# Causal attention on one core: diagonal chunks shared by two query groups, value products in batches of eight

## The chip, the core and the metric

One core of a Trainium2 chip. The metric is the time of one execution in device microseconds; 4098.67 us is the median of three runs (4098.40 to 4099.44). PE is TensorE (matmuls and transposes), DVE is VectorE, ACT is ScalarE, POOL is GpSimd, SP issues the DMAs.

## The reference, cut to what matters

A layer norm, then a causal attention with 16 heads of width 16 over 4 sequences of 2048 tokens, and a mixture-of-experts feed-forward on the same normalised input; both are added to `x`. The change touches the attention only. For each of 64 pairs of sequence and head:

```python
scores = relu(q @ k.T) * R_hat[None]             # R_hat: a decay by distance, one table per head
scores = where(causal, -inf, scores)             # keys behind the query are masked
attn   = softmax(scores / sqrt(16), axis=-1)
ctx    = attn @ val
```

## The kernel before

The program has three blocks one after the other: a small table, the feed-forward with the projections of q, k and v, and from about 1669 us on the attention (`attention`, L502), in which everything below happens.

**Units.** A unit `u` is one sequence and head; there are 64. Its 2048 queries are 16 tiles of 128; four tiles make a quad `q` (0 to 3), and a tile's place in its quad is `r`. Tile `t = 4q + r` has `t + 1` key blocks of 128, so a unit has 136 blocks. The quads come in the order 3, 0, 2, 1 (`order`, L545).

**Scores.** A slot is a piece of one tile's scores of at most 1024 keys: tiles 0 to 7 have one, tiles 8 to 15 two, 24 in a unit. `score` (L855) on PE multiplies q by k into PSUM; two slots fit there (two banks each), so slot `s` waits until DVE has read slot `s - 2` (semaphore `scaled`). DVE's `scale` (L789 and on, instruction on L800) multiplies by the decay, writes to the tile's row in SBUF (`rows`) and takes the running maximum (`row_max`, a short second instruction). `less_max` (L809) subtracts the maximum from the whole row. DVE's order is: scale slot `s`, then `less_max` of the tile that ended with slot `s - 1`. So the last tile's `less_max` stands behind the scale of the next slot. POOL then masks the diagonal block (L734).

**Chunks.** A chunk is what one exponential reads: up to four blocks of 128 queries by 128 keys, one key block `k` for the tiles `r` of a quad that have it. `transposed` (L869, instruction L877) brings the chunk's blocks through PE into a PSUM bank (three banks in a ring), ACT exponentiates it into one of eight buffers `probs` (L745), and `output` (L883, instruction L892) multiplies by the values: a block's product has 32 columns of the array and goes to strip `r` of 32 PSUM partitions, so blocks of different `r` can stand side by side in the array. A block is two matmul instructions there. Each quad has four diagonal key blocks: the first is whole, the second has three blocks, and the last two (two blocks and one, of which two belong to `r = 3`) share a chunk (L555). That makes 36 chunks a unit, 2304 in all, four a unit with two blocks on one strip.

**Order of the work on PE.** It is written out ahead. For each chunk `c`: its transposes, then the scores that a planner (L597 to L609) places there, then, every fourth chunk, the products of four chunks, which end two chunks back (`BATCH, LAG_P = 4, 2`, L577; `batch_after`). The planner keeps scores `LEAD = 76` key blocks ahead of the transposes, provided that the row to be overwritten has been transposed. After a unit's last products come four transposes (fold, L900), and in 12 of the units also two groups of transposes and two of projections (L907, L918), with an addition on DVE for each (L827). ACT copies the two halves of the accumulator out (L754).

Of the kernel before, what the change touches and what calls it, by code (L numbers as in the profile page):

```python
# [8 lines left out]
ACT = mybir.ActivationFunctionType  # L9

P = 128
# [8 lines left out]
G = 512  # L20
# [478 lines left out]
NTOP = 32  # L499


def attention(nc, q_parts, k_parts, v_dram, y_dram, table, wo, ident, out):  # L502

    ctx = ExitStack()
    with ctx:  # L505
# [22 lines left out]
        ACC = 4 + NTB  # L528
# [13 lines left out]
        inv_done, normed = sem("inv_done"), sem("normed")  # L542
        projected = sem("projected")

        order = [q for i in range(NQ // 2) for q in (NQ - 1 - i, i)]  # L545
        tiles, slots, chunks = [], [], []
        for u in range(NU):
            for q in order:
                for r in range(QUAD):
                    t = QUAD * q + r  # L550
                    slots += [(len(tiles), k, min(SLOT, (t + 1) * P - k)) for k in range(0, (t + 1) * P, SLOT)]
                    tiles.append((u, q, r))
                t0 = QUAD * q
                blocks = [[(k, r) for r in range(QUAD) if k <= t0 + r] for k in range(t0 + QUAD)]
                chunks += [(u, q, b) for b in blocks[:-2] + [blocks[-2] + blocks[-1]]]  # L555
        NS, NC = len(slots), len(chunks)
        tile_at = {uqr: n for n, uqr in enumerate(tiles)}
# [5 lines left out]
        chunk_at = {(u, q, k): c for c, (u, q, blocks) in enumerate(chunks) for k, r in blocks}  # L563
        last_of_quad = {(u, q): c for c, (u, q, blocks) in enumerate(chunks)}
# [5 lines left out]
        def row_free(s):  # L570
            n, k0, kn = slots[s]
            u, q, r = tiles[n]
            return chunk_at[u - 1, q, (k0 + kn) // P - 1] if u else -1

        freed = [max([-1] + [row_free(x) for x in range(max(0, s - 8), s)]) for s in range(NS)]

        BATCH, LAG_P, LAG_E, LAG_F = 4, 2, 1, 4  # L577
        LEAD = 76
        batch_after = {c: range(c - LAG_P - BATCH + 1, c - LAG_P + 1) for c in range(BATCH - 1 + LAG_P, NC, BATCH)}
        batch_after[NC - 1] = range(max(max(ks) for ks in batch_after.values()) + 1, NC) if NC - 1 not in batch_after else range(min(batch_after[NC - 1]), NC)  # L580
        output_at = {k: c for c, ks in batch_after.items() for k in ks}
        evac_after, fold_after, ctx_after, proj_after = {}, {}, {}, {}
        for u in range(NU):
            for half in range(2):
                c = output_at[last_of_quad[u, order[2 * half + 1]]]
                evac_after.setdefault(min(c + LAG_E, NC - 1), []).append((u, half))
            fold_after.setdefault(min(c + LAG_F, NC - 1), []).append(u)
        evacs_before = {c: sum(output_at[last_of_quad[u, order[2 * half + 1]]] < c for u in range(NU) for half in range(2)) for c in batch_after}
# [8 lines left out]
        slots_after, made = {-1: []}, 0  # L597
        while key_blocks[made] <= LEAD:
            slots_after[-1].append(made)
            made += 1  # L600
        made_at = {-1: made}
        t_blocks = 0
        for c in range(NC):
            slots_after[c] = []
            while made < NS and key_blocks[made] <= t_blocks + LEAD and row_free(made - 2) < c:
                slots_after[c].append(made)
                made += 1
# [32 lines left out]
        def bank_of(kind, i):  # L640
            return ps[:, 4 + ring_at[kind, i] % NTB, :]
# [7 lines left out]
        LOADS = 5  # L649
# [88 lines left out]
        def _(act_e):  # L738
            def read(kind, i, dst, src, func, scale=1.0):
                act_e.wait_ge(t_psum, ring_at[kind, i] + 1)  # L740
                nc.scalar.activation(dst, src, func, scale=scale).then_inc(t_read, 1)  # L741

            def exponent(c):
                m = len(chunks[c][2])
                if c >= NPROB:  # L745
                    act_e.wait_ge(pv_done, c - NPROB + 1)
                read("chunk", c, probs[c % NPROB][:, 0:m * P], bank_of("chunk", c)[:, 0:m * P], ACT.Exp, SM_SCALE)

            def accumulated(u, half):
                q0, q1 = sorted(order[2 * half:2 * half + 2])  # L750
                if u >= 2 and half == 0:
                    act_e.wait_ge(t_psum, ring_at["fold", u - 2] + 1)
                act_e.wait_ge(pv_done, max(batch_after[output_at[last_of_quad[u, order[2 * half + 1]]]]) + 1)
# [94 lines left out]
        def _(pe):  # L848
            mm = nc.tensor.matmul
            pe.wait_ge(consts, 2)  # L850

            def score(s, i):
                n, k0, kn = slots[s]
                u, q, r = tiles[n]
                t, k = QUAD * q + r, k0 + i * G  # L855
                wd = min(G, kn - i * G)
                if i == 0:
                    if s == first_slot[u]:
                        pe.wait_ge(qk_in[u % 2], 16 * LOADS * (u // 2 + 1))
                    if s >= 2:  # L860
                        pe.wait_ge(scaled, s - 1)
                ins = mm(ps[:, 2 * (s % 2) + i, 0:wd], qx[u % 2][:, t * P:(t + 1) * P], kx[u % 2][:, k:k + wd], start=True, stop=True)  # L862
                if (i + 1) * G >= kn:
                    ins.then_inc(s_psum, 1)

            def transposed(c):
                u, q, blocks = chunks[c]
                n = tile_at[u, q, QUAD - 1]
                if blocks[0][0] == 0:  # L869
                    pe.wait_ge(row_done, n + 1)  # L870
                if blocks[-1][0] >= QUAD * q:
                    pe.wait_ge(diag_done, n + 1)
                wait_for_bank(pe, "chunk", c)
                pieces = [(s, i) for s in slots_after[c] for i in range((slots[s][2] + G - 1) // G)]
                bank = bank_of("chunk", c)
                for i, (k, r) in enumerate(blocks):
                    last = nc.tensor.transpose(bank[:, i * P:(i + 1) * P], rows[q][:, r, k * P:(k + 1) * P], ident[:])  # L877
                    if i + 1 == len(blocks):
                        last.then_inc(t_psum, 1)
                for s, i in pieces:  # L880
                    score(s, i)

            def output(c):  # L883
                u, q, blocks = chunks[c]
                if blocks[0][0] == 0:
                    if c == first_chunk[u]:
                        pe.wait_ge(vx_done, u + 1)
# [3 lines left out]
                for i, (k, r) in enumerate(blocks):  # L891
# [30 lines left out]
            for s in slots_after[-1]:  # L922
                for i in range((slots[s][2] + G - 1) // G):
                    score(s, i)
            for c in range(NC):
                transposed(c)
                for k in batch_after.get(c, ()):
# [114 lines left out]
```

## Time and profile before

| | us |
|---|---|
| median of three runs | 4098.67 |
| the profiled execution | 4097.44 |
| its span, first to last instruction | 4095.7 |
| PE busy in the span | 3916.2 |
| DVE busy | 2800.9 |
| ACT busy | 1690.9 |
| POOL busy | 842.9 |

The profile is of one execution. A busy share over the whole span mixes the feed-forward, in which PE is the only full engine, with the attention. What the change can do is read in the attention, and there in one unit, since units repeat to a hundredth of a microsecond. Matmuls are pipelined and their ends are modelled: the time that a group of matmuls takes is read from its start to the start of the next.

### The profile page before, as it was taken

To read this page: it belongs to the slowest core of one execution; us is meant where nothing else is said; L and a number is where in the kernel's file an instruction comes from. 1 tells how busy PE (TensorE), PEld (TensorE's weight loads), DVE (VectorE), ACT (ScalarE), POOL (GpSimd) and SP (SyncE) were. 2 spreads that over 40 slices of the span, in tenths; PEclk is the share of its full clock that TensorE was granted. 3 is DMA by queue.
4 is the path that set the end of the run, shared out by engine and by line. 5 is a ranking of instruction groups with operands and counts; after the bars stand their busy time and mean duration, and the time that the engine had idled before them with its cause. 6 is when DMAs were issued, how large, how long until landed. Compare 5 with 4: busy or idle time off the path is not lost. (4 is left out here: it accounts for less than half of the span.)

```text
span 4095.7 us, 88280 instructions
## 1 busy us (share of the span) xinstructions
PE 3916.2 (96%) x34048; PEld 2660.4 (65%) x34048; DVE 2800.9 (68%) x5593; ACT 1690.9 (41%) x3217; POOL 842.9 (21%) x1486
## 2 busy tenths in 40 slices
PE   5999999999999999699999999999999999999998
PEld 2555555555555555477777777777777777777777
DVE  3444444444444443499999988889888889888886
ACT  2222222222222221155555555555555555555554
POOL 1333333333333333011111111111111111111110
PEclk9999999999999999799999999999999999999999
DMA  3100100110100000321222212222222223222221
GB/s 97 32 31 31 31 31 31 31 31 31 31 31 31 31 26 26 118 59 52 62 63 63 60 59 71 68 66 80 61 74 70 60 70 84 62 64 64 74 70 36
DMA packets 111171, 221.11 MB, mean 54 GB/s; under 512 B 8160, under 2 KB 85472, under 8 KB 102624
## 3 DMA queue, kind: packets, MB, share of 16 engines
q1 hardware_dynamic: 106672, 210.29, 17.5%
q8 instruction: 245, 4.01, 0.4%
q10 hardware_dynamic: 4144, 5.91, 0.4%
q14 instruction: 110, 0.90, 0.1%
HBM read 165.70 MB, written 50.47 MB: 53 GB/s over the span
## 5 line engine op out<-in xcount | busy, mean ns | idle before, releaser
L741 ACT ACTIVATE probs<-ps_attn 128x512 f32<-128x512 f32 (+1 forms) x2304 | 1244.8, 573 | 1022.3 <-PE ps_attn L877 996.5
L877 PE MATMUL ps_attn<-ident,rows 128*128 128x128 f32 x8704 | 1222.6, 276 | 0.2 <-ACT probs L741 0.2
L877 PEld LDWEIGHTS ps_attn<-ident,rows 128*128 128x128 f32 x8704 | 984.0, 141 | 225.0 <-issue 90.0
L800 DVE CUSTOM_DVE_ANT_0 rows<-ps_attn,factor 128x1024 f32<-128x1024 f32 (+7 forms) x1024 | 1006.2, 983 | 170.1 <-PE ps_attn L862 164.4
L862 PE MATMUL ps_attn<-kx,qx 128*128 128x512 bf16 (+3 forms) x2560 | 714.2, 350 | 125.2 <-DVE row_max L800 94.7
L809 DVE TENSOR_SCALAR rows<-rows,row_max 128x1664 f32<-128x1664 f32 (+15 forms) x1024 | 800.2, 782 | 0.0
L734 POOL TENSOR_SCALAR_AFFINE_SELECT rows<-rows 128x128 f32<-128x128 f32 x1024 | 299.7, 293 | 2033.3 <-DVE rows L809 2033.3
L892 PE MATMUL ps_attn<-probs,vx 128*32 128x128 f32 x17408 | 677.3, 276 | 0.0
L892 PEld LDWEIGHTS ps_attn<-probs,vx 128*32 128x32 f32 x17408 | 522.5, 109 | 174.3 <-issue 173.3
L369 DVE TENSOR_TENSOR act<-ps,silu_w 128x512 f32<-128x512 f32 x256 | 175.1, 689 | 641.1 <-POOL silu_w L185 641.1
L185 POOL TENSOR_TENSOR silu_w<-silu,weightT 128x512 f32<-128x512 f32 x256 | 338.4, 1322 | 1075.6 <-ACT silu L254 1075.6
L800 DVE CUSTOM_DVE_ANT_0 rows<-ps_attn,factor,row_max 128x640 f32<-128x640 f32 (+7 forms) x512 | 416.5, 814 | 89.4 <-PE ps_attn L862 88.5
L254 ACT ACTIVATE silu<-ps 128x512 f32<-128x512 f32 x256 | 152.9, 597 | 649.3 <-PE ps L443 501.2
L862 PEld LDWEIGHTS ps_attn<-kx,qx 128*128 128x128 bf16 x2560 | 235.8, 98 | 208.4 <-DVE row_max L800 160.1
L443 PE MATMUL ps<-loraT,b_sb 128*128 128x512 f32 x512 | 261.4, 592 | 0.0
L442 PE MATMUL ps<-xnT,wg_sb 128*128 128x512 f32 x512 | 242.2, 596 | 5.5 <-DVE b_sb L359 5.5
L447 PE MATMUL ps<-loraT,b_sb 128*128 128x512 f32 x512 | 240.8, 593 | 1.2 <-DVE act L369 1.2
L442 PE MATMUL ps<-xnT,wu_sb 128*128 128x512 f32 x512 | 240.6, 592 | 0.0
L464 PE MATMUL ps<-wd_sb,both 128*128 128x256 f32 x1024 | 231.4, 379 | 0.0
L456 PE MATMUL ps<-act,a_sb 128*128 128x512 f32 x512 | 222.3, 592 | 0.0
L464 PEld LDWEIGHTS ps<-wd_sb,both 128*128 128x128 f32 x1024 | 194.6, 190 | 33.3 <-issue 7.6
L194 POOL TENSOR_TENSOR both<-act 128x512 f32<-128x512 f32 x128 | 184.0, 1443 | 27.5 <-DVE act L369 27.5
(97 smaller groups left out, 2328.5 us busy)
## 6 DMA issues: line engine op xcount, KB each, us to landing
factor<-table SPq DMA_DIRECT2D x64, 1024.0 KB, 19.2
qx<-q_parts SPq DMA_DIRECT2D x64, 384.0 KB
kx<-k_parts SPq DMA_DIRECT2D x128, 192.0 KB
q_parts<-parts SPq DMA_DIRECT2D x96, 128.0 KB
k_parts<-parts SPq DMA_DIRECT2D x96, 128.0 KB
x_sb<-x SPq DMA_DIRECT2D x16, 512.0 KB, 3.9
v_dram<-v_sb SPq DMA_DIRECT2D x16, 512.0 KB, 3.8
y_dram<-y_sb SPq DMA_DIRECT2D x16, 512.0 KB, 2.9
```

The lines of the kernel that those rows point to most:

```text
L185: nc.gpsimd.tensor_tensor(silu_w[:, n % 3, :], silu[:, n % 3, :], weightT[i][:, s, :], ALU.mult).then_inc(silu_w_done, 1)
L442: mm(out, w[:, d, cols], xnT[i][:, d, :], start=(d == 0), stop=False)
L443: last = mm(out, b[:, cols], loraT[i][:, 0, a, :], start=False, stop=True)
L447: last = mm(out, b[:, cols], loraT[i][:, 1, a, :], start=False, stop=True, skip_group_check=True)
L464: mm(out, both[:, f, tile], wd_sb[:, f, :], start=(f == 0), stop=False)
L734: nc.gpsimd.affine_select(out=diag, in_=diag, compare_op=ALU.is_ge, fill=MASKED, base=0, pattern=[[-1, P]], channel_multiplier=1).then_inc ...
L741: nc.scalar.activation(dst, src, func, scale=scale).then_inc(t_read, 1)
L800: nc.vector.tensor_tensor_reduce(out=rows[q][:, r, k0:k0 + kn], in0=ps[:, 2 * (s % 2):2 * (s % 2) + 2, :].rearrange("p a b -> p (a b)")[:, ...
L809: nc.vector.tensor_scalar(row, row, 0.0, top[:, s % NTOP:s % NTOP + 1], ALU.max, ALU.subtract).then_inc(row_done, 1)
L862: ins = mm(ps[:, 2 * (s % 2) + i, 0:wd], qx[u % 2][:, t * P:(t + 1) * P], kx[u % 2][:, k:k + wd], start=True, stop=True)
L877: last = nc.tensor.transpose(bank[:, i * P:(i + 1) * P], rows[q][:, r, k * P:(k + 1) * P], ident[:])
L892: last = mm(ps[r * QW:(r + 1) * QW, ACC, q * P:(q + 1) * P], vx[u % 2][:, k, :], probs[c % NPROB][:, i * P:(i + 1) * P], start=(k == 0), s ...
```

## The change

Quads 3 and 0 make one half of a unit, quads 2 and 1 the other. The diagonal blocks behind the first are put together across the two quads of a half: where the long quad has `r` from `i` up, the short one fills the rest, with its strips mirrored (`strip`). Every chunk then has four blocks on four strips: 34 chunks a unit, 2176 in all. The products come in batches of eight chunks (`NPROB` 12 buffers). The planner counts progress in two parts, 0.625 of it by chunks and 0.375 by chunks whose products are done, with `LEAD = 84`. The scores of a chunk stand behind its transposes, as before. ACT's copy behind the fold becomes two instructions, one of which reads the mirrored strips.

```diff
-NPROB = 8
+NPROB = 12
...
-        order = [q for i in range(NQ // 2) for q in (NQ - 1 - i, i)]
+        NH = NQ // 2
+        pairs = [(NQ - 1 - i, i) for i in range(NH)]
+        strip = lambda q, r: r if q >= NH else QUAD - 1 - r
...
-                blocks = [[(k, r) for r in range(QUAD) if k <= t0 + r] for k in range(t0 + QUAD)]
-                chunks += [(u, q, b) for b in blocks[:-2] + [blocks[-2] + blocks[-1]]]
+                    chunks += [(u, half, [(q, r, k) for r in range(QUAD)]) for k in range(QUAD * q + 1)]
+                chunks += [(u, half, [(q, r, QUAD * q + i) for q, i in zip(pair, (i, QUAD - i)) for r in range(i, QUAD)]) for i in range(1, QUAD)]
...
-        BATCH, LAG_P, LAG_E, LAG_F = 4, 2, 1, 4
-        LEAD = 76
+        BATCH, LAG_P, LAG_E, LAG_F = 8, 2, 1, 4
+        LEAD, T_SHARE = 84, 0.625
...
-            while made < NS and key_blocks[made] <= t_blocks + LEAD and row_free(made - 2) < c:
-                slots_after[c].append(made)
-                made += 1
-            t_blocks += len(chunks[c][2])
+            slots_after[c] = next_slots(c, QUAD * (T_SHARE * (c + 1) + (1 - T_SHARE) * outputs))
+            for k in batch_after.get(c, ()):
+                outputs += 1
...
-                read("fold", u, o_t[u % 2][:].rearrange("p t c -> p (t c)"), bank_of("fold", u), ACT.Copy)
+                nc.scalar.activation(o[:, 0:NH], bank[:, 0:NH, ::-1, :], ACT.Copy)
+                nc.scalar.activation(o[:, NH:NQ], bank[:, NH:NQ], ACT.Copy).then_inc(t_read, 1)
...
-                for i, (k, r) in enumerate(blocks):
-                    last = mm(ps[r * QW:(r + 1) * QW, ACC, q * P:(q + 1) * P], vx[u % 2][:, k, :], probs[c % NPROB][:, i * P:(i + 1) * P],
-                              start=(k == 0), stop=(k == QUAD * q + r))
+                for q, r, k in blocks:
+                    a = strip(q, r)
+                    last = mm(ps[a * QW:(a + 1) * QW, ACC, q * P:(q + 1) * P], vx[u % 2][:, k, :], probs[c % NPROB][:, a * P:(a + 1) * P],
+                              start=(k == 0 and q >= NH), stop=(k == QUAD * q + r), skip_group_check=(q < NH))
```

`next_slots(c, progress)` takes slots while the key blocks made are at most `progress + LEAD` and the row of the slot two back has been transposed by chunk `c`.

## Rows read from the trace of the kernel before

**Rows 1.** The page: span, and each engine's busy time.
```profile
span 4095.7 us, 88280 instructions
PE 3916.2 (96%) x34048; PEld 2660.4 (65%) x34048; DVE 2800.9 (68%) x5593; ACT 1690.9 (41%) x3217; POOL 842.9 (21%) x1486
```

**Rows 2.** Fold to fold: length; busy PE, PEld, DVE, ACT, POOL; clock; DMA; GB/s.
```profile
2332.00:2368.63 36.63, 35.13 (x460) 27.46 (x456) 33.21 (x68) 20.72 (x40) 5.09 (x18) 1.00 0.19 59
2368.63:2408.22 39.59, 38.53 (x477) 30.44 (x473) 33.83 (x68) 20.83 (x40) 4.96 (x17) 1.00 0.18 55
2408.22:2444.40 36.18, 34.69 (x457) 27.02 (x453) 32.77 (x67) 20.23 (x39) 5.02 (x17) 1.00 0.30 89
```

**Rows 3.** Waits in the plain unit, 2408.22 to 2444.40: total, times, longest.
```profile
DVE rows L800 <- PE ps_attn L862: 3.3, 6, 0.8
...
PE ps_attn L862 <- DVE row_max L800: 1.5, 3, 0.8
```

**Rows 4.** The timeline of PE: start, length, instructions.
```profile
2402.84 0.61 PE L862 MATMUL ps_attn<-kx,qx 128*128 128x512 bf16 x2 [0.17 <-DVE row_max L800]
2403.37 1.30 PE L892 MATMUL ps_attn<-probs,vx 128*32 128x128 f32 x28
2404.60 1.09 PE L877 MATMUL ps_attn<-ident,rows 128*128 128x128 f32 x8
...
2406.95 0.33 PE L862 MATMUL ps_attn<-kx,qx 128*128 128x384 bf16 x1
2407.20 1.08 PE L892 MATMUL ps_attn<-probs,vx 128*32 128x128 f32 x32
2408.22 0.66 PE L900 MATMUL ps_attn<-ident,o_parts 128*128 128x128 f32 x4
2408.71 0.60 PE L877 MATMUL ps_attn<-ident,rows 128*128 128x128 f32 x4
2409.14 0.59 PE L862 MATMUL ps_attn<-kx,qx 128*128 128x512 bf16 x2
2409.58 1.04 PE L877 MATMUL ps_attn<-ident,rows 128*128 128x128 f32 x8
2410.45 0.38 PE L862 MATMUL ps_attn<-kx,qx 128*128 128x512 bf16 x1
...
2420.86 0.43 PE L862 MATMUL ps_attn<-kx,qx 128*128 128x512 bf16 x2
```

**Rows 5.** The timeline of DVE in the same stretch.
```profile
2402.70 0.08 DVE L800 DVE_READ_ACCUMULATOR2_ANT row_max<- 128x1 f32 x1
...
2409.78 1.22 DVE L800 CUSTOM_DVE_ANT_0 rows<-ps_attn,factor 128x1024 f32<-128x1024 f32 x1 [0.82 <-PE ps_attn L862]
2410.93 0.08 DVE L800 DVE_READ_ACCUMULATOR2_ANT row_max<- 128x1 f32 x1
...
2421.47 0.88 DVE L800 CUSTOM_DVE_ANT_0 rows<-ps_attn,factor,row_max 128x640 f32<-128x640 f32 x1 [0.39 <-PE ps_attn L862]
```

**Rows 6.** By line and shape, 1560 to 4040 us: count, busy, mean ns, idle before.
```profile
L741 ACT ACTIVATE probs<-ps_attn 128x512 f32<-128x512 f32 x1767 | 1004.5, 597 | 686.7 <-PE ps_attn L877 675.8 <-PE ps_attn L892 0.5 <-issue 0.2
...
L800 DVE CUSTOM_DVE_ANT_0 rows<-ps_attn,factor 128x1024 f32<-128x1024 f32 x573 | 700.0, 1222 | 159.5 <-PE ps_attn L862 154.0
...
L809 DVE TENSOR_SCALAR rows<-rows,row_max 128x2048 f32<-128x2048 f32 x64 | 82.0, 1281 | 0.0
L800 DVE CUSTOM_DVE_ANT_0 rows<-ps_attn,factor,row_max 128x1024 f32<-128x1024 f32 x64 | 81.8, 1278 | 0.8
```

**Rows 7.** Groups by line: the projections and their additions.
```profile
L918 PE MATMUL ps_attn<-wo_sb,ctxT 128*128 128x256 f32 x256 | 59.9, 380 | 0.0
...
L827 DVE TENSOR_TENSOR y<-ps_attn,y 128x512 f32<-128x512 f32 x32 | 21.9, 688 | 29.6 <-PE ps_attn L918 23.6 <-DMA y<-y_dram 6.0
```

**Rows 8.** Stretches at the attention's start, columns as in the second group.
```profile
1706.00:1710.00 4.00, 1.72 (x4) 0.45 (x5) 4.00 (x12) 0.00 (x0) 0.92 (x4) 0.50 0.71 208
...
1718.00:1722.00 4.00, 4.00 (x57) 3.21 (x56) 3.54 (x8) 2.29 (x4) 0.56 (x2) 1.00 0.89 302
```

More of the change, by code:

```diff
@@ L543, in attention @@
         projected = sem("projected")
-        order = [q for i in range(NQ // 2) for q in (NQ - 1 - i, i)]
+        NH = NQ // 2
+        pairs = [(NQ - 1 - i, i) for i in range(NH)]
+        strip = lambda q, r: r if q >= NH else QUAD - 1 - r
         tiles, slots, chunks = [], [], []
         for u in range(NU):
[L548 to L553, printed above, removed]
-                blocks = [[(k, r) for r in range(QUAD) if k <= t0 + r] for k in range(t0 + QUAD)]
-                chunks += [(u, q, b) for b in blocks[:-2] + [blocks[-2] + blocks[-1]]]
+            for half, pair in enumerate(pairs):
+                for q in pair:
+                    for r in range(QUAD):
+                        t = QUAD * q + r
+                        slots += [(len(tiles), k, min(SLOT, (t + 1) * P - k)) for k in range(0, (t + 1) * P, SLOT)]
+                        tiles.append((u, q, r))
+                    chunks += [(u, half, [(q, r, k) for r in range(QUAD)]) for k in range(QUAD * q + 1)]
+                chunks += [(u, half, [(q, r, QUAD * q + i) for q, i in zip(pair, (i, QUAD - i)) for r in range(i, QUAD)]) for i in range(1, QUAD)]
         NS, NC = len(slots), len(chunks)
+        assert all(sorted(strip(q, r) for q, r, k in blocks) == list(range(QUAD)) for u, half, blocks in chunks)
         tile_at = {uqr: n for n, uqr in enumerate(tiles)}
@@ L562, in attention @@
         last_chunk = [c - 1 for c in first_chunk[1:] + [NC]]
-        chunk_at = {(u, q, k): c for c, (u, q, blocks) in enumerate(chunks) for k, r in blocks}
-        last_of_quad = {(u, q): c for c, (u, q, blocks) in enumerate(chunks)}
+        chunk_at = {(u, *block): c for c, (u, half, blocks) in enumerate(chunks) for block in blocks}
+        last_of_half = {(u, half): c for c, (u, half, blocks) in enumerate(chunks)}
         ends_tile = lambda s: s + 1 == NS or slots[s + 1][0] != slots[s][0]
@@ L584, in attention @@
             for half in range(2):
-                c = output_at[last_of_quad[u, order[2 * half + 1]]]
+                c = output_at[last_of_half[u, half]]
                 evac_after.setdefault(min(c + LAG_E, NC - 1), []).append((u, half))
             fold_after.setdefault(min(c + LAG_F, NC - 1), []).append(u)
-        evacs_before = {c: sum(output_at[last_of_quad[u, order[2 * half + 1]]] < c for u in range(NU) for half in range(2)) for c in batch_after}
+        evacs_before = {c: sum(output_at[last_of_half[u, half]] < c for u in range(NU) for half in range(2)) for c in batch_after}
         for b in range(B):
@@ L595, in attention, with next_slots @@
                     proj_after.setdefault(min(c + 19 + 8 * half, NC - 1), []).append((b, g, half))
-        slots_after, made = {-1: []}, 0
-        while key_blocks[made] <= LEAD:
-            slots_after[-1].append(made)
-            made += 1
-        made_at = {-1: made}
-        t_blocks = 0
-        for c in range(NC):
-            slots_after[c] = []
-            while made < NS and key_blocks[made] <= t_blocks + LEAD and row_free(made - 2) < c:
-                slots_after[c].append(made)
-                made += 1
-            t_blocks += len(chunks[c][2])
+        made, made_at = 0, {}
+        def next_slots(c, progress):
+            nonlocal made
+            first = made
+            while made < NS and (key_blocks[made] <= progress + LEAD or c == NC - 1) and (made < 2 or row_free(made - 2) <= c):
+                made += 1
+            return range(first, made)
+        slots_first, slots_after = next_slots(-1, 0), {}
+        outputs = 0
+        for c in range(NC):
+            slots_after[c] = next_slots(c, QUAD * (T_SHARE * (c + 1) + (1 - T_SHARE) * outputs))
+            for k in batch_after.get(c, ()):
+                outputs += 1
             made_at[c] = made
@@ L743, in exponent @@
             def exponent(c):
-                m = len(chunks[c][2])
                 if c >= NPROB:
                     act_e.wait_ge(pv_done, c - NPROB + 1)
-                read("chunk", c, probs[c % NPROB][:, 0:m * P], bank_of("chunk", c)[:, 0:m * P], ACT.Exp, SM_SCALE)
+                read("chunk", c, probs[c % NPROB][:], bank_of("chunk", c), ACT.Exp, SM_SCALE)
             def accumulated(u, half):
-                q0, q1 = sorted(order[2 * half:2 * half + 2])
+                q1, q0 = pairs[half]
                 if u >= 2 and half == 0:
                     act_e.wait_ge(t_psum, ring_at["fold", u - 2] + 1)
-                act_e.wait_ge(pv_done, max(batch_after[output_at[last_of_quad[u, order[2 * half + 1]]]]) + 1)
+                act_e.wait_ge(pv_done, max(batch_after[output_at[last_of_half[u, half]]]) + 1)
                 nc.scalar.activation(o_parts[u % 2][:, q0:q1 + 1:q1 - q0, :], ps[:, ACC, :].rearrange("p (q c) -> p q c", c=P)[:, q0:q1 + 1:q1 - q0, :],
@@ L850, in _, with scores @@
             pe.wait_ge(consts, 2)
-            def score(s, i):
+            def scores(s):
                 n, k0, kn = slots[s]
                 u, q, r = tiles[n]
[L855 to L864, printed above, removed]
@@ L866, in transposed @@
-            def transposed(c):
[L867 to L872, printed above, removed]
-                wait_for_bank(pe, "chunk", c)
-                pieces = [(s, i) for s in slots_after[c] for i in range((slots[s][2] + G - 1) // G)]
-                bank = bank_of("chunk", c)
-                for i, (k, r) in enumerate(blocks):
[L877 to L881, printed above, removed]
+                if s == first_slot[u]:
+                    pe.wait_ge(qk_in[u % 2], 16 * LOADS * (u // 2 + 1))
@@ new lines, in scores @@
+                if s >= 2:
+                    pe.wait_ge(scaled, s - 1)
+                at = (QUAD * q + r) * P
+                for i, k in enumerate(range(k0, k0 + kn, G)):
+                    wd = min(G, k0 + kn - k)
+                    last = mm(ps[:, 2 * (s % 2) + i, 0:wd], qx[u % 2][:, at:at + P], kx[u % 2][:, k:k + wd], start=True, stop=True)
+                last.then_inc(s_psum, 1)
+            def transposed(c):
+                u, half, blocks = chunks[c]
+                for q in sorted({q for q, r, k in blocks}):
+                    n = tile_at[u, q, QUAD - 1]
+                    if blocks[0][2] == 0:
+                        pe.wait_ge(row_done, n + 1)
+                    if blocks[-1][2] >= QUAD * q:
+                        pe.wait_ge(diag_done, n + 1)
+                wait_for_bank(pe, "chunk", c)
+                for q, r, k in blocks:
+                    at = strip(q, r) * P
+                    last = nc.tensor.transpose(bank_of("chunk", c)[:, at:at + P], rows[q][:, r, k * P:(k + 1) * P], ident[:])
+                last.then_inc(t_psum, 1)
@@ L883, in output @@
             def output(c):
[L884 to L887, printed above, removed]
+                u, half, blocks = chunks[c]
+                if c == first_chunk[u]:
+                    pe.wait_ge(vx_done, u + 1)
                 if c == min(batch_after[output_at[c]]) and evacs_before[output_at[c]]:
@@ L890, in output @@
                 pe.wait_ge(t_read, read_count["chunk", c])
[L891 to L893 removed]
+                for q, r, k in blocks:
+                    a = strip(q, r)
+                    last = mm(ps[a * QW:(a + 1) * QW, ACC, q * P:(q + 1) * P], vx[u % 2][:, k, :], probs[c % NPROB][:, a * P:(a + 1) * P],
+                              start=(k == 0 and q >= NH), stop=(k == QUAD * q + r), skip_group_check=(q < NH))
                 last.then_inc(pv_done, 1)
@@ L920, in project @@
                 last.then_inc(t_psum, 1)
-            for s in slots_after[-1]:
-                for i in range((slots[s][2] + G - 1) // G):
-                    score(s, i)
+            for s in slots_first:
+                scores(s)
             for c in range(NC):
                 transposed(c)
+                for s in slots_after[c]:
+                    scores(s)
                 for k in batch_after.get(c, ()):
```

4 lines of the change are left out of this document (3 added, 1 removed).

## The prediction

> **What bounds the kernel now.** I read the page first: PE is busy for 96% of the span and no other engine for more than 68% [rows 1]. That says nothing of the attention yet, so I cut the trace from fold to fold. A plain unit takes 36.18 us, with PE busy for 34.69 and DVE for 32.77 of it [rows 2]. So PE is ahead of DVE by 6% only, and the waits of one unit show both directions: DVE waits for scores six times, 3.3 us in all, and PE waits for DVE three times, 1.5 us [rows 3]. ACT (20.23 us) and POOL (5.02 us) are far off [rows 2]. Two engines are near full, and only two score slots stand between them. Of the 64 units, the first and the last apart, 62 run like this; with 12 of them go projections, which add 0.44 and 3.40 us in two neighbouring stretches [rows 2].
>
> **What PE saves.** From the timeline [rows 4]: eight transposes after scores start at 2409.58 and the next instruction at 2410.45, so a chunk of four costs 0.437 us. A batch of 32 value products takes 1.02 us to the next start (2407.20 to 2408.22). One of 28, with a chunk that has two blocks on one strip, takes 1.23 (2403.37 to 2404.60): fewer instructions, more time. So the time goes by rounds of four blocks abreast, about 0.219 us each. Around it, 384 columns of scores take 0.25 us before a batch instead of 0.16 (384/512 of the 0.216 us that half of a 1024 slot takes, 2409.14 to 2409.58), and the first four transposes behind it 0.49 instead of 0.437. From 2406.95 to 2408.71 are 1.76 us; less 0.163 and 0.437 that leaves 1.16, of which four rounds are 0.875: a batch costs 0.286 us whatever is in it.
> Before, a unit has 36 chunks + 4 extra rounds = 40 rounds and 9 batches: 40 x 0.2187 + 9 x 0.286 = 11.32 us. After, 34 rounds and 4.25 batches: 7.44 + 1.22 = 8.65 us. **PE saves 2.67 us a unit**, half from rounds and half from batches; over 62 units that is 166 us. Transposes (136 blocks) and scores stay as they are. PE's own work falls to about 31.5 us, below DVE's.
>
> **What DVE allows.** DVE's work is not touched. Counted from start to start it is 32.16 us a unit: its 32.77 us count the tail of an instruction ahead of each stall, some 0.07 us, as a full scale shows (1222 ns long, 1.15 from 2409.78 to 2410.93) [rows 5, 6]. So the unit will take 32.16 us plus what DVE waits for PE, which is 4.0 us now. The batch decides that. While it runs there are no scores, and it grows from 1.16 us to 8 x 0.2187 + 0.286 = 2.04 us. I walked this through for the 17 batches after which the pattern repeats (four units), taking the slots behind each chunk from the new planner's rule and these rules from rows:
> - a score slot costs PE 0.432 us for 1024 keys and in proportion for less [rows 4];
> - DVE can start 0.64 us after a 1024 slot's start, so 0.21 after its end (2409.14 to 2409.78), and 0.34 after the end of a tile's second piece (2420.86 to 2421.47, 640 keys) [rows 4, 5];
> - PE can start a slot 0.14 us after the end of the scale two back (2402.70 to 2402.84) [rows 4, 5];
> - a scale of 1024 keys takes 1.15 us, as a second piece 1.20, and the pass behind it 1.20 us for 2048 keys, each 0.07 below its mean; shorter ones less, by the rows of their own shapes in the same view [rows 6].
>
> One batch as a sample, behind chunk 41 of the pattern, time 0 at its start. DVE then still has 0.28 us of one scale, a full scale (1.15) and a pass of 0.86, until 2.29. PE: batch until 2.04, transposes until 2.48, scores of 512 keys until 2.69, ready at 3.03. DVE waits 0.74 us. In the rest of that cycle PE waits 0.87 us for DVE, since behind a batch the planner places two or three slots and PSUM holds two. The batches cost DVE, from chunk 25 on: 0.57, 1.13, 0.74, 1.15, 0.36, 0.85, 1.69, 0.75, 0.76, 0.38, 2.03, 0.48, 0.08, 0.81, 0.82, 1.41, 0.68: 14.69 us, mean 0.86. **A unit is then 32.16 + 14.69 / 4 = 35.83 us, 0.36 less than 36.19**; 62 x 0.36 = 22 us. Of PE's 2.67 us, 2.3 go into waiting for `row_max`.
>
> **The smaller edits.** In projection units PE's 3.84 us now meet waits of PE, but their two additions add 2 x 0.69 us to DVE [rows 7]. The gain lies between 0 and 3.84 - 1.38 = 2.46 us in each of 12, so 0 to 30 us; I take 10, since a projection of 1.7 us sits in one cycle whose PE waits are about 1 us and partly elsewhere. The first unit and the tail, where no scores are left and PE alone bounds, give about 1 us. Exponentials fall from 2304 to 2176, all of 512 columns at 0.60 us [rows 6]: eight, 4.8 us, fit into the 6.4 us of a cycle (35.83 / 4.25 = 8.43) without its batch. The fold's copy in two instructions adds at most 0.4 us to ACT in a unit, hidden by its 16 us of slack; without that slack it would cost 0.4 a unit. Mirrored strips have no row. Four abreast cost what they cost now, so nothing, if the array doesn't care which quad a strip is of; at worst each shared chunk takes a round more, 6 x 0.219 = 1.3 us a unit. Twelve buffers instead of eight hold what a batch of eight needs, so no wait on `pv_done`; were there one, ACT's slack would take it. The long quad's diagonal blocks are now transposed behind the short quad's, so their rows come free later, but the slots that overwrite them follow four chunks or more behind: no wait. DMAs are the same.
>
> **Sum.** 22 + 10 + 1 = 33 us from the profiled execution's 4097.4 us (its span of 4095.7 and 1.7 around it) gives 4064.4; the median of the runs stood 1.2 us above that execution, so **4065 us**.
>
> **The rivals.**
> - *PE stays the bound, and all 166 us land.* For it: PE is the engine that is 96% busy. Against it: DVE would have to wait 33.5 - 32.2 = 1.3 us a unit, 0.3 a batch, in place of 0.86, and a batch with the transposes and scores behind it (2.04 + 0.44 + 0.43 + 0.21 = 3.1 us) is longer than what two slots hold in most cycles. 4098.7 - 166 = 3932 us; half of it would be near 3985.
> - *Slower: DVE starves more than I count.* The place is the dead time from the last slot before a batch to the first one behind it. Each 0.1 us more there costs 0.1 x 4.25 x 62 = 26 us; from 0.13 us a batch on, the change loses. At 0.2 us (a late exponential at the batch's end, or a bank of the ring that is not free behind it) it is 4065 + 53 = 4118 us. Against it: the exponentials have 1.6 us a cycle to spare.
> - *The shared chunks are not four abreast.* Then each batch is longer by 6 x 0.219 / 4.25 = 0.31 us, all of it dead time: 4065 + 81 = 4146 us. The two blocks on one strip, 1.23 against 1.02 us [rows 4], are what this looks like.
> - *The clock.* While PE waited for DVE at the start of the attention (busy 1.72 of 4 us) the granted clock was 0.50, that is 1.2 GHz; it was 1.00 once PE was busy throughout [rows 8]. The change makes PE wait about 4 us a unit, in places 2 us at a time, where it waits 1.5 now [rows 3]. If a twentieth of the 2290 us ran at the lower level, PE's 31.5 us of a unit would be 63 there: 114 x (63 / 35.8 - 1) = 87 us, 4152 us. Against it: the units of now, with their waits, are at 1.00 [rows 2]. The Trainium skill has a rule that speaks for this rival ("TensorE: Matmul & The Clock Gate", section "A second HAM failure mode: psum-queue depth-cycling"): short idle stretches of PE between groups of matmuls that cycle through PSUM banks can let the clock gate fall back again and again. By that rule the change would lose; in the plain units the trace does not show it.
> - *No change:* the low end of my own case, where the walk is off by 0.35 us in 36.
>
> **How the numbers follow.** The coupled case has 0.65; its own range is 4030 to 4100, from 30 us for the projections to a walk that is off by 1%. Rival one has 0.13, two 0.10, three and four 0.04 each, nothing at all 0.04. The range for 8 in 10 takes in most of rival two and the half-way case of rival one: 3985 to 4125; left out are the full gain and the two lengthy losses. A measurement of this kernel can tell 0.2%, 8 us, from no change. Faster by more: 0.57 of the coupled case and 0.13 = 0.70. Within: 0.06 + 0.03 = 0.09. Slower: 0.02 + 0.10 + 0.08 + 0.01 = 0.21.
>
> **What would show it.** Right: fold to fold 35.8 us, DVE still busy for 32.8 of it; DVE's waits on scores about 3.7 us, in four or five long ones right behind batches; PE's waits on `row_max` near 4 us; 64 value products in 1.9 us to the next start; 34 exponentials a unit. Wrong: a batch of 64 that takes over 2.0 us, PE idle on ACT, a granted clock below 1.00, or DVE's waits behind batches well off 0.86 us on average. The weakest step is the walk, since 1% of it is the whole gain.

## The result and the profile after

The changed kernel takes 4119.43 us (median of five runs, 4117.85 to 4121.75) against 4098.99 us: a ratio of 1.0049, interval 1.0034 to 1.0064. It is slower by 20 us, where 4065 was forecast. The page of the changed kernel, its span and the busy time of each engine:

```profile
span 4117.6 us, 87053 instructions
...
PE 3783.8 (92%) x33777; PEld 2604.6 (63%) x34048; DVE 2786.4 (68%) x5593; ACT 1654.4 (40%) x3153; POOL 843.1 (20%) x1486
```

PE is busy for 132 us less than in [rows 1] and the span is 22 us longer: what PE saves, and more, it now waits. (Some matmul records are missing, as the two counts of PE and PEld show, so the 92% is a little low.) ACT has 64 instructions fewer: 128 exponentials fewer and 64 copies more.

The work of PE now repeats after 17 batches, four units, so the window to compare with is four units long. It begins and ends at the same batch; columns as in [rows 2]. Behind it stand four plain units of the kernel before:

```profile
2778.56:2923.91 145.35, 129.85 (x1792) 104.23 (x1808) 130.22 (x265) 78.57 (x153) 20.10 (x68) 1.00 0.30 80
```

```profile
1789.20:1933.96 144.76, 138.77 (x1813) 108.12 (x1809) 131.10 (x265) 80.89 (x156) 20.09 (x68) 1.00 0.19 60
```

That is 36.34 us a unit, where the kernel before has 36.19 and the prediction 35.83. DVE's busy time per unit is 32.56, as before to 1%. The waits in the changed kernel's window (total, times, longest):

```profile
DVE rows L806 <- PE ps_attn L868: 13.6, 13, 2.0
PE ps_attn L868 <- DVE row_max L806: 13.1, 20, 1.9
...
PE ps_attn L882 <- POOL rows L738: 1.4, 1, 1.4
DVE rows L806 <- remote: 1.3, 2, 0.7
```

The last two lines are waits of the same kind under another name. In front of each, the record of one of the slot's matmuls is missing, so the view names another releaser; the timelines show the slot there. In the four units before:

```profile
DVE rows L800 <- PE ps_attn L862: 13.4, 24, 0.8
...
PE ps_attn L862 <- DVE row_max L800: 6.0, 12, 0.8
```

DVE loses about as much as ever (14.9 us against 13.4), but in few long waits; PE's waits have more than doubled. The timeline of PE shows one cycle, from a batch to the next:

```profile
2830.09 1.96 PE L894 MATMUL ps_attn<-probs,vx 128*32 128x128 f32 x64
2831.98 0.66 PE L882 MATMUL ps_attn<-ident,rows 128*128 128x128 f32 x4
2832.47 0.76 PE L868 MATMUL ps_attn<-kx,qx 128*128 128x384 bf16 x2
2833.66 0.39 PE L868 MATMUL ps_attn<-kx,qx 128*128 128x512 bf16 x1 [0.43 <-DVE row_max L806]
2833.88 0.60 PE L882 MATMUL ps_attn<-ident,rows 128*128 128x128 f32 x4
2834.80 0.45 PE L868 MATMUL ps_attn<-kx,qx 128*128 128x512 bf16 x2 [0.32 <-DVE row_max L806]
2835.08 1.04 PE L882 MATMUL ps_attn<-ident,rows 128*128 128x128 f32 x8
2836.34 0.50 PE L868 MATMUL ps_attn<-kx,qx 128*128 128x512 bf16 x2 [0.21 <-DVE row_max L806]
2836.67 0.60 PE L902 MATMUL ps_attn<-ident,o_parts 128*128 128x128 f32 x4
2837.11 1.69 PE L882 MATMUL ps_attn<-ident,rows 128*128 128x128 f32 x12
2838.64 0.54 PE L868 MATMUL ps_attn<-kx,qx 128*128 128x512 bf16 x2
2839.02 0.60 PE L882 MATMUL ps_attn<-ident,rows 128*128 128x128 f32 x4
2839.55 1.95 PE L894 MATMUL ps_attn<-probs,vx 128*32 128x128 f32 x64
```

And DVE's, of its instructions before and behind the waits at these two batches, with the first instruction behind two other batches around them:

```profile
2807.88 1.22 DVE L806 CUSTOM_DVE_ANT_0 rows<-ps_attn,factor 128x1024 f32<-128x1024 f32 x1 [1.64 <-PE ps_attn L868]
...
2830.48 0.89 DVE L815 TENSOR_SCALAR rows<-rows,row_max 128x1280 f32<-128x1280 f32 x1
2832.97 0.62 DVE L806 CUSTOM_DVE_ANT_0 rows<-ps_attn,factor,row_max 128x384 f32<-128x384 f32 x1 [1.61 <-PE ps_attn L868]
...
2840.23 0.62 DVE L815 TENSOR_SCALAR rows<-rows,row_max 128x768 f32<-128x768 f32 x1
2842.56 1.23 DVE L806 CUSTOM_DVE_ANT_0 rows<-ps_attn,factor 128x1024 f32<-128x1024 f32 x1 [1.71 <-PE ps_attn L868]
...
2909.86 0.82 DVE L806 CUSTOM_DVE_ANT_0 rows<-ps_attn,factor 128x640 f32<-128x640 f32 x1 [1.99 <-PE ps_attn L868]
```

To be seen: the batch of 64 products takes 1.89 us to the next start, as forecast. DVE runs dry behind it, 1.61 us. Then three slots stand behind the first chunk's transposes. PE stops in front of the third, and again in front of the next two, 0.96 us in all, because the two places in PSUM are still unread. The transposes queued behind those slots wait too, though the views show hardly any wait of theirs for DVE. They come late: from 2836.67 to 2838.64 PE does sixteen in a row (four of the fold, twelve of chunks), no scores among them, and reaches the next batch with DVE short of work. That costs DVE the next 1.71 us.

The granted clock fell five times in the changed attention while scores were made, for some 3.5 us each; in the kernel before it did not fall between the attention's start and its last 2 us. PE's timeline at one fall, and at the same place four units later, where it did not fall:

```profile
2035.09 0.22 PE L868 MATMUL ps_attn<-kx,qx 128*128 128x128 bf16 x1
2037.17 0.28 PE L868 MATMUL ps_attn<-kx,qx 128*128 128x256 bf16 x1 [1.86 <-DVE row_max L806]
...
2039.32 1.91 PE L882 MATMUL ps_attn<-ident,rows 128*128 128x128 f32 x8
2041.03 1.06 PE L868 MATMUL ps_attn<-kx,qx 128*128 128x512 bf16 x2
2042.02 1.21 PE L894 MATMUL ps_attn<-probs,vx 128*32 128x128 f32 x36
...
2184.21 0.28 PE L868 MATMUL ps_attn<-kx,qx 128*128 128x256 bf16 x1 [1.87 <-DVE row_max L806]
...
2186.19 1.04 PE L882 MATMUL ps_attn<-ident,rows 128*128 128x128 f32 x8
2187.06 0.59 PE L868 MATMUL ps_attn<-kx,qx 128*128 128x512 bf16 x2
2187.58 1.96 PE L894 MATMUL ps_attn<-probs,vx 128*32 128x128 f32 x64
```

The stretches around the fall, columns as in [rows 2]:

```profile
2034.00:2038.50 4.50, 2.63 (x23) 2.13 (x21) 4.50 (x9) 2.13 (x5) 0.29 (x1) 1.00 0.13 53
2038.50:2042.00 3.50, 3.08 (x11) 2.05 (x11) 2.24 (x10) 1.88 (x4) 1.17 (x4) 0.53 0.16 61
2042.00:2046.00 4.00, 3.95 (x80) 3.38 (x80) 2.82 (x6) 1.00 (x2) 0.29 (x1) 0.99 0.00 0
```

From the slot behind the long wait to the batch are 4.85 us (2037.17 to 2042.02) instead of 3.37: 1.5 us a fall, 7 us for five. At 0.53, nearly all of the stretch ran at the lower level, 1.2 GHz; PE had stood for 1.86 us just before.

### The profile page after: what moved, and what is told of

Same layout as the page of the kernel before. It is cut to its first block and busy times, and to the rows that moved or that the text cites. A ratio compares the mean times of both kernels' runs of the same rounds, so it can differ in the third digit from the quotient of the medians.

```text
span 4117.6 us, 87053 instructions
## 1 busy us (share of the span) xinstructions
PE 3783.8 (92%) x33777; PEld 2604.6 (63%) x34048; DVE 2786.4 (68%) x5593; ACT 1654.4 (40%) x3153; POOL 843.1 (20%) x1486
## 5 line engine op out<-in xcount | busy, mean ns | idle before, releaser
L745 ACT ACTIVATE probs<-ps_attn 128x512 f32<-128x512 f32 x2176 | 1191.7, 599 | 1120.9 <-PE ps_attn L882 1113.2
L882 PE MATMUL ps_attn<-ident,rows 128*128 128x128 f32 x8704 | 1178.8, 276 | 28.4 <-POOL rows L738 22.9
L882 PEld LDWEIGHTS ps_attn<-ident,rows 128*128 128x128 f32 x8704 | 994.4, 141 | 190.9 <-issue 52.9
L868 PE MATMUL ps_attn<-kx,qx 128*128 128x512 bf16 (+3 forms) x2289 | 635.9, 349 | 250.9 <-DVE row_max L806 206.3
L894 PE MATMUL ps_attn<-probs,vx 128*32 128x128 f32 x17408 | 532.3, 274 | 0.0
L894 PEld LDWEIGHTS ps_attn<-probs,vx 128*32 128x32 f32 x17408 | 459.1, 110 | 72.2 <-issue 71.6
L868 PEld LDWEIGHTS ps_attn<-kx,qx 128*128 128x128 bf16 x2560 | 220.3, 98 | 425.4 <-DVE row_max L806 344.6
```

The costliest lines, as they stand in the source:

```text
L868: last = mm(ps[:, 2 * (s % 2) + i, 0:wd], qx[u % 2][:, at:at + P], kx[u % 2][:, k:k + wd], start=True, stop=True)
L882: last = nc.tensor.transpose(bank_of("chunk", c)[:, at:at + P], rows[q][:, r, k * P:(k + 1) * P], ident[:])
L894: last = mm(ps[a * QW:(a + 1) * QW, ACC, q * P:(q + 1) * P], vx[u % 2][:, k, :], probs[c % NPROB][:, a * P:(a + 1) * P], start=(k == 0 and ...
```

## The experiments

Each of 12 kernels has its profile. The times are medians of four executions (the three kernels with a lighter DVE ran once each), and the kernel before stood at 4098.81 to 4099.45 us beside them. Two theories run through what was expected. By the gap theory, DVE's loss comes from the dead time at a batch, from the last slot ahead of it to the first one behind it. By the bunching theory, the slots that the planner crowds behind a batch make PE stand, since only two fit.

### The parts alone

The change has three parts that can be had apart: shared chunks, batches of eight, and the planner's new placement (`T_SHARE`, `LEAD`). Batches of eight in the kernel before:

```diff
-        BATCH, LAG_P, LAG_E, LAG_F = 4, 2, 1, 4
+        BATCH, LAG_P, LAG_E, LAG_F = 8, 2, 1, 4
...
-NPROB = 8
+NPROB = 12
```

> The kernel before with batches of eight (and twelve buffers), nothing shared, its own planner. Gap theory: PE saves 1.3 us a unit, but a batch is 2.2 us long and DVE starves: slower than the changed kernel, 4130 to 4190 us. If PE's own work counted: 62 x 1.3 = 80 us less than before, near 4018 us.

Measured: 4119.59 us, ratio 1.0046 [1.0029, 1.0063]. Slower, so the batch alone loses, though it takes 4.5 x 0.286 = 1.3 us of work a unit from PE; but less slow than the gap theory had it. Two plain units there:

```profile
1860.24:1932.99 72.75, 66.99 (x896) 54.83 (x904) 65.10 (x134) 40.20 (x78) 10.05 (x35) 1.00 0.21 60
```

A unit is 36.38 us, 0.19 more than before, so the saved work is gone even where the clock is full. The granted clock also fell eleven times while scores were made; at the 1.5 us that a fall costs in the changed kernel, that is an estimated 16 of the 20 us lost.

The changed kernel with batches of four (and its own placement):

```diff
-        BATCH, LAG_P, LAG_E, LAG_F = 8, 2, 1, 4
+        BATCH, LAG_P, LAG_E, LAG_F = 4, 2, 1, 4
```

> The changed kernel with batches of four chunks instead of eight; shared chunks, planner and buffers stay. Gap theory (the long batch leaves DVE without scores, and that eats PE's saving): a batch is 1.16 us instead of 2.04, PE's work 32.7 us a unit, so a unit takes 34.6 to 35.3 us, 4005 to 4060 us in all, and no fall of the granted clock inside the attention. Sharing theory (rows that come free later and the masks of two quads awaited at once are what costs): still at or above 4099 us.

Measured: 4002.26 us, ratio 0.9763 [0.9747, 0.9780], a little better than expected. Batches of eight cost the changed kernel 117 us.

The changed kernel with batches of eight, but the scores placed evenly again:

```diff
-        LEAD, T_SHARE = 84, 0.625
+        LEAD, T_SHARE = 76, 1.0
```

> The changed kernel with the planner of before in effect: LEAD 76 and a share of 1.0, so scores go by chunks alone and no longer gather behind the batches. Gap theory: the first slot behind a batch comes up to two chunks later, the gap grows by some 0.2 to 0.4 us a batch: 4150 to 4220 us. If instead the bunching is what makes PE wait (three slots behind a batch, room for two), it is faster: 4060 to 4100 us.

Measured: 4019.02 us, ratio 0.9804 [0.9787, 0.9820]. This is where my theory at that time fell: I held that only the dead time at a batch matters, so that scores close behind it must help. The opposite is true, by 100 us, and more than the other theory's range allowed. Four units, columns as in [rows 2], and the two waits in them:

```profile
1877.46:2017.59 140.13, 129.59 (x1810) 104.22 (x1809) 130.08 (x265) 79.46 (x153) 20.26 (x68) 1.00 0.23 62
```

```profile
PE ps_attn L868 <- DVE row_max L806: 10.2, 18, 1.4
DVE rows L806 <- PE ps_attn L868: 9.9, 14, 1.5
```

PE's and DVE's busy times are those of the changed kernel to 0.3 us; 5.2 us of waits are gone, on both engines at once. PE's timeline behind a batch there:

```profile
1886.32 1.95 PE L894 MATMUL ps_attn<-probs,vx 128*32 128x128 f32 x64
1888.21 0.66 PE L882 MATMUL ps_attn<-ident,rows 128*128 128x128 f32 x4
1888.70 0.59 PE L868 MATMUL ps_attn<-kx,qx 128*128 128x512 bf16 x2
1889.13 1.04 PE L882 MATMUL ps_attn<-ident,rows 128*128 128x128 f32 x8
1890.00 0.27 PE L868 MATMUL ps_attn<-kx,qx 128*128 128x256 bf16 x1
1890.62 0.61 PE L868 MATMUL ps_attn<-kx,qx 128*128 128x512 bf16 x2 [0.35 <-DVE row_max L806]
```

PE gets through a whole chunk's transposes before it stands in front of a slot, and waits 0.35 us and in the rest of that cycle 0.20, where the cycle shown of the changed kernel has 0.96. These are two different cycles of the 17; the fair comparison is the sum over four units, 10.2 us against 13.1 and the 1.4 under another name.

Of the two numbers in that edit, one alone:

```diff
-        LEAD, T_SHARE = 84, 0.625
+        LEAD, T_SHARE = 84, 1.0
```

> The changed kernel with only the share set to 1.0 and the lead left at 84. Theory one (the bunching behind the batch): the placement is as even as with lead 76, only eight key blocks earlier, so the same time as there, 4010 to 4030 us. Theory two (the longer lead is what hurts, since rows are to be overwritten earlier): 4090 to 4120.

Measured: 4041.50 us, ratio 0.9861 [0.9845, 0.9878]. The share alone brings 78 of the 100 us, the lead the other 22, which were not expected by the theory that the bunching is all. The split is not clean. Counted from the plans, the scores are on average 78 key blocks ahead of the transposes in the changed kernel, 80 with the pair 76 and 1.0, and 88 with 84 and 1.0: setting the share alone also moves them ahead. What a longer lead costs there stays open; the 100 us is the step at nearly the same mean lead.

The shared chunks with an even placement and the batches of before (both edits above at once, `BATCH` 4 and `LEAD, T_SHARE` 76, 1.0):

> The shared chunks alone: batches of four, and the scores placed evenly as the kernel before places them (lead 76, no part of the progress counted by products). Theory one (what made the changed kernel lose is the placement of scores: behind a batch of eight it puts 1.74 slots of keys into one chunk, and PE, which works in order, stands in front of the third piece until DVE has read the first): with batches of four it puts 1.0 there, which two score slots hold, so taking the bunching away is worth little: 3980 to 4005 us, against the 4002 of the kernel with batches of four and the changed placement. Theory two (scores directly behind a batch shorten DVE's dead time, and the bunching pays where two slots hold it): without them DVE waits longer behind most batches, 4010 to 4040.

Measured: 3973.28 us, ratio 0.9693 [0.9677, 0.9709]: 125.5 us faster than before, and faster than both theories' ranges. Four units and their waits:

```profile
1863.50:2000.30 136.80, 132.16 (x1811) 103.19 (x1810) 130.13 (x265) 80.22 (x152) 20.23 (x68) 1.00 0.22 63
```

```profile
DVE rows L806 <- PE ps_attn L868: 6.2, 16, 0.6
...
PE ps_attn L868 <- DVE row_max L806: 4.6, 8, 0.9
```

A unit is 34.20 us. PE does more than in the changed kernel (132.2 us against 129.85) and the kernel is 146 us faster.

| chunks | batch | scores placed | us |
|---|---|---|---|
| as before | 4 | evenly | 4098.8 |
| as before | 8 | evenly | 4119.6 |
| shared | 4 | evenly | 3973.3 |
| shared | 4 | as changed | 4002.3 |
| shared | 8 | evenly | 4019.0 |
| shared | 8 | as changed (the change) | 4119.4 |

"Evenly" is not quite one placement. The changed planner counts chunk `c` as done when it places the scores behind it, the planner of before does not. So with the same `LEAD` of 76 the rows with shared chunks have their scores four key blocks, one chunk, further ahead than the first two rows. The shared chunks at exactly the lead of before were not run, nor was a longer lead in the kernel before, so 125.5 us is the price of both together. An estimate: the prediction's rules for its walk, stepped through by a short program (below), give 34.9 us a unit at the lead of before in place of 34.2, which would make some 40 of the 125.5 us the lead's.

### The dead time at a batch

In the chunk behind a batch, scores ahead of the transposes:

```diff
-                transposed(c)
-                for s in slots_after[c]:
-                    scores(s)
+                early = c - 1 in batch_after
+                if early:
+                    for s in slots_after[c]:
+                        scores(s)
+                transposed(c)
+                for s in () if early else slots_after[c]:
+                    scores(s)
```

> The changed kernel, but in the chunk behind a batch the scores stand ahead of the four transposes. Nothing is saved on any engine; the gap without scores is 0.44 us shorter at each batch. Gap theory: 0.4 x 4.25 x 62 = 105 us less if all of it lands, so 4010 to 4075 us. Clock theory (the falls of the granted clock are the loss): those cost 8 us in all, so at most 4111 to 4120 us.

Measured: 4039.83 us, ratio 0.9856 [0.9839, 0.9872], in the middle of what was expected.

DVE's subtraction of the last tile before a batch directly behind its own scale, so that its work lies in front of the dead time:

```diff
+            before_batch = {made_at[c] - 1 for c in batch_after if made_at[c] < NS and ends_tile(made_at[c] - 1)}
...
-                if s and ends_tile(s - 1):
+                if s and ends_tile(s - 1) and s - 1 not in before_batch:
                     less_max(s - 1)
+                if s in before_batch:
+                    less_max(s)
```

> The changed kernel, but for the last slot ahead of a batch, where it ends a tile (9 of 17 batches), DVE subtracts the maximum right behind that slot's scale, not behind the next one. No work changes, DVE has something to do in the gap. Gap theory: about 0.5 us for 9 batches in four units, 1.2 us a unit, 77 us: 4020 to 4080 us. PE theory or clock theory: 4111 to 4120 us.

Measured: 4061.99 us, ratio 0.9909 [0.9893, 0.9926]. Both edits leave the work of every engine as it is and only move an instruction at the batch; they give 80 and 57 us, some three quarters of the full price (105 and 77) that was put on them. Part of it is the clock, which fell five times in the changed kernel and here not at all and once, at 1.5 us a fall. So the dead time does cost what the gap theory says, in the main. It was only not all.

### Is PE's saving real?

Both kernels with DVE's subtraction cut to the last 128 keys of a tile, so that DVE is far from full. The edit leaves out most of the subtraction, and the exponential's factor becomes 1e-9:

```diff
-SM_SCALE = 1.0 / HD ** 0.5
+SM_SCALE = 1e-9
...
-                row = rows[q][:, r, 0:k0 + kn]
+                row = rows[q][:, r, k0 + kn - P:k0 + kn]
```

The changed kernel:

> The changed kernel with DVE made lighter: the subtraction of the maximum is done for the last 128 keys of a tile only, and the exponential's scale is 1e-9 (both are left out of the computation that way). DVE's work falls from 32.2 to about 24 us a unit, so it no longer binds. If PE's saving is real, a unit falls to PE's own 31.5 us and little more: 3810 to 3860 us, and 62 x 2.67 = 166 us below the kernel before with the same cut. If the shared chunks or long batches don't save PE time, the two are equal.

The kernel before:

> The kernel before with the same cut on DVE (subtraction for 128 keys only, exponential's scale 1e-9). PE's own work is 34.2 us a unit, its waits of 1.9 us go: 3975 to 4000 us.

Measured: 4000.37 and 3999.22 us. The second as expected; the first a surprise: no gain at all, with DVE busy for 71% of the time. The same stretch, 2400 to 3200 us, of the changed kernel so cut:

```profile
2400.00:3200.00 800.00, 749.55 (x10254) 607.71 (x10254) 571.75 (x1494) 446.22 (x862) 112.53 (x381) 1.00 0.26 71
```

and of the kernel before so cut:

```profile
2400.00:3200.00 800.00, 796.01 (x10287) 629.79 (x10279) 576.63 (x1496) 460.17 (x886) 113.33 (x382) 1.00 0.26 71
```

The latter is bound by PE alone. The former leaves PE idle for 50 us, and its waits say for what:

```profile
PE ps_attn L868 <- DVE row_max L806: 49.0, 77, 1.5
```

DVE, busy for 71%, is not the bound by the sum of its work. My reading was that it is waited for because PE wants a third slot while DVE still reads the first. So the same cut with even placement (`LEAD, T_SHARE` 76, 1.0):

> As the changed kernel with DVE's subtraction cut to the last 128 keys of a tile and the exponential's factor at 1e-9 (4000 us, in which PE still waited for DVE), and scores placed evenly. What it leaves out: most of the subtraction, so the softmax. Theory one (the bunched slots held PE up even with a light DVE): the saving of PE's work now lands against the 3999 us of the light kernel before, 166 us of work less what PE still waits: 3840 to 3900. Theory two (a batch of eight starves DVE whatever the placement, and PE waits in turn): 3960 to 4000.

Measured: 3876.96 us. The saving lands, 122 us against the light kernel before. Four units and PE's wait in them:

```profile
1862.10:1993.10 131.00, 127.62 (x1809) 104.80 (x1808) 100.41 (x265) 79.41 (x153) 20.24 (x68) 1.00 0.24 66
```

```profile
PE ps_attn L868 <- DVE row_max L806: 3.4, 9, 0.6
```

PE's own work is thus (131.0 - 3.4) / 4 = 31.9 us a unit. The light kernel before took 34.5 from fold to fold, with next to no waits: 2.6 us less, where 2.67 was forecast. (A wait is counted from the modelled end of the matmul ahead of it, so the 3.4 us is a little short and the 31.9 an upper bound.)

### Versions that beat both

Shared chunks, batches of four, the changed placement, and the two edits at the batch:

> Shared chunks, batches of four, scores ahead of the transposes behind a batch, and the subtraction in the gap. Gap theory: what is left above PE's 32.7 us a unit shrinks further from the 34.6 of batches of four alone: 3925 to 3985 us. If those two edits only help long batches: 3990 to 4005 us.

Measured: 3967.92 us, ratio 0.9680 [0.9664, 0.9696]. And with even placement as well:

> Shared chunks, batches of four, even placement, scores ahead of the transposes in the chunk behind a batch, the last subtraction pulled ahead of the batch. Theory one: against the same with the changed placement (3968 us) little is left to gain, since batches of four hold what is placed behind them: 3945 to 3970. Theory two (slots directly behind a batch pay, the more so when they stand ahead of the transposes): slower, 3970 to 4000.

Measured: 3966.44 us, ratio 0.9677 [0.9660, 0.9693]. That is no difference to the one above, and only 7 us better than shared chunks placed evenly. On the changed placement the two edits were worth 34 us (4002.26 to 3967.92), so they do not help long batches only; on the even one little is left to mend at the batch.

## Why the prediction was wrong

The forecast was the coupled case, and its mechanism holds: PE's work falls, DVE's does not, and nearly all of PE's saving turns into waits for `row_max`. The sign came from a small remainder, and its terms were mis-sized. They add up, against the span, to +22 us in place of -33:

- **What DVE allows: the walk.** This is the step that failed. It put DVE's waits at 14.69 us in four units, 0.86 a batch; the trace has 145.35 - 4 x 32.16 = 16.7 us, 0.98 a batch. So a unit took 36.34 us, not 35.83, and 62 units gave +9 us, not -22. At 0.12 us a batch more than forecast, rival two's point of decision (0.13) is all but reached in this one term. The walk was right at some batches: 1.69 us of wait forecast for the seventh, 1.61 plus 0.07 of the tail traced. It failed at three, the fourth, the eighth (at 2839.55) and the sixteenth of the 17, counted from chunk 25 on: 1.15, 0.75 and 1.41 forecast; 1.64, 1.71 and 1.99, each with 0.07 of the tail, traced. That is 2.2 us too little in these three; the other fourteen together were forecast 0.9 too high, and the rest is in stops too short for a line. For the eighth I know the slip, though the walk is not printed in full: I had put the fold's transposes ahead of a slot that they stand behind, and taken the transposes before the batch as quicker than they ran, so the cycle before was 0.6 us longer than I walked it, and DVE had less work left when the batch began. The prediction had said that 1% of the walk is the whole gain; it was 1.4% out.

  What failed was the walking, not the rules. Stepped through by a short program over the whole order of work, the walk's rules, with DVE's times by shape from its rows, give 36.2 us a unit for the changed kernel and 36.2 for the kernel before: no gain. At the three batches they give 1.5, 1.5 and 1.9 us. For the shared chunks with batches of four they give 34.2 (even) and 34.7 (as changed), for batches of eight placed evenly 35.1; the traces have 34.20, 34.67 and 35.03. These are estimates, made after the runs.
- **The projections.** Taken as -10 us, within 0 to -30. Fifteen times four units take 2238.6 us (from 1738.2 on); 15 x 145.35 are 2180.3, the clock's falls 7: 51 us are left for projections, where they were 12 x 3.84 = 46. So +5, outside the bound, which excluded a loss without a reason. That PE's free time lies in front of slots, where a projection that stands elsewhere cannot use it, is my reading; it was not tried, so the cause stays open.
- **The clock.** The sum had nothing for it; it cost 7 us. Rival four's mechanism is there, at a twelfth of its price, and a long wait of PE (1.86 us four times, 1.47 once) precedes each fall. The section of the Trainium skill quoted there ("TensorE: Matmul & The Clock Gate", "A second HAM failure mode: psum-queue depth-cycling") speaks of PE idling for very short times, often, between groups of matmuls. These five falls bear it out in part: the clock falls and comes back, but each time behind one long wait.
- **The ends.** -1 forecast; what is left of +22 after +9, +5 and +7 is 1.

What held: 2.67 us of PE work a unit (2.6 in the light kernels); 1.9 us for 64 products, so rival three is out; DVE's busy time; the exponentials, 2176 in all, with no wait of PE for ACT worth a row. Rival one is out as well. For it, PE would have had to stay the bound, and even with a light DVE it was not in the changed kernel, until the scores were placed evenly.

Rival two, the slower one, named the right place and the right price per batch. Its causes (a late exponential, a bank not free) were not seen; it was DVE's stock of work that was smaller.

The deeper fault is one of looking. The prediction used the planner's new placement as a given ("two or three slots and PSUM holds two") and booked PE's waits behind it as harmless, since PE had time to spare. But PE works in order: while it stands in front of a slot, it does not do the transposes behind, and then the next batch comes late. The runs put a price on each part: the shared chunks, with the lead one chunk longer, gain 125.5 us; batches of eight cost 46 on top of them (4019.0 - 3973.3; four falls of the clock, some 6 us, are in it), for all that they take 1.2 us of work a unit from PE; the placement costs 100 more. I costed these three as one and so saw a small sum of large terms.

## What to carry to other kernels

When two engines are near full and coupled by two buffers, work taken from one of them can count for nothing when its pieces get longer: here a longer uninterrupted group starved the other engine, though it saved work. Placing more pieces behind the gap than there are buffers did not help; the engine that works in order then stands in front of the third and delays everything behind it. A walk through such a pattern is better done by program than: the rules were good to 0.2 us a unit, the hand was not. Cost each part of a change by itself, and try it alone, before adding the parts up.

## What the runs showed of the hardware

In the changed kernel a fall of the granted clock followed a single long wait of PE: it stood for 1.86 us up to 2037.17, and the stretch from 2038.5 to 2042 was granted 0.53, most of it at 1.2 GHz, where the one before had 1.00. Four of the five falls came in the same cycle of the 17, behind waits of 1.86 us; the same wait of 1.87 us passed elsewhere without one, so the wait alone does not settle it. Among the kernels that do the whole work, those with batches of four had no fall as long as scores were made. Those with batches of eight had up to eleven (the kernel before with batches of eight), four with the scores placed evenly at either lead, one with the subtraction ahead of the batch, none with the scores first.
